# Queries packed two heads to a slot, and the first batch's key norms ahead of its query norms

### What does this kernel compute?

```python
x = x + _L0_attn_a_ref(_layernorm(x, axis=-1), Wq, Wkv, Wout)
...
q, k, v = (l2norm(q), l2norm(k), l2norm(v))
sim = jnp.einsum('bhid,bhjd->bhij', q, k)
attn = jnp.square(jax.nn.relu(sim))
out = jnp.einsum('bhij,bhjd->bhid', attn, v)
out = tanh_norm(out)            # tanh(n) * out / max(n, eps)
out = out.transpose(0, 2, 1, 3).reshape(b, n, h * d)
return out @ Wout
```

### What was edited?

The queries are packed as the keys are, two heads to a slot, so a batch has two banks (`q`, `k`) in place of three. From batch 1 on ScalarE copies the query bank once to `qp` and squares it there; GpSimd multiplies `qp` twice by a column of ones and zeros (`own`), which makes the tiles for the even groups and the odd groups with zero rows. For batch 0 ScalarE makes both from the bank, with the column as its scale. Batch 0's query squares move to GpSimd, and their sums join those of batch 2; `indp` gets a second half for them. TensorE makes batch 0's key sums ahead of the first score. Three filler transposes change their place and number.

```diff
-            group(0, 0)
-            group(0, 1)
+            keys(0)
             pe.wait_ge(cs("wpl"), 2)
-            group(0, 2)
-            fill_idle(4, "xT", 1)
+            queries(0)
+            keep_busy(6)
+            pair_sums(0)
             score(0)
+            transpose_norms(0)
             transpose_tokens(1)
-            pair_sums(0)
-            transpose_norms(0)
+            keep_busy(10)
...
-                if b < 2:
-                    fill_idle(4 if b == 0 else 8, "g", n, 0)
+                if b == 1:
+                    fill_idle(8, "q", n)
...
-                    for j in (0, 2, 1):
-                        group(n, j)
+                    queries(n)
+                    keys(n)
...
+            def wait_queries(b, g):
+                if b:
+                    pe.wait_ge(A("odd") if g % 2 else A("even"), b)
+                elif g % 2:
+                    pe.wait_ge(*freed("q", 0))
+                else:
+                    pe.wait_ge(A("even0"), 1)
...
-                pe.wait_ge(A("sqq"), 2 * (n + 1))
+                after(pe, A("sqq"), n)
+                if n == 2:
+                    pe.wait_ge(A("sq0"), 2)
                 pe.wait_ge(A("sqk"), n + 1)
...
+                if n == 2:
+                    for c in range(2):
+                        mm(PS[SLOT * c:SLOT * (c + 1), bank, 0:L], indp[:, 1, :], sq0[:, c, :], False, False)
...
-            def square_queries(n, k):
-                pool.wait_ge(*freed("g", n, 2 * k))
-                pool.wait_ge(*full("nb", n - 1))
-                g.tensor_tensor(qs[:, k, :], qk[:, n % 2, 2 * k, 0:L], qk[:, n % 2, 2 * k, L:2 * L], ALU.add).then_inc(A("qs"), 1)
-                pool.wait_ge(A("qs"), 2 * n + k + 1)
-                g.tensor_tensor(sqq[:, k, :], qs[:, k, :], qs[:, k, :], ALU.mult).then_inc(A("sqq"), 1)
...
+            def split_queries(n):
+                pool.wait_ge(*freed("q", n))
+                after(pool, A("S"), 2 * NG * (n - 1))
+                for par, done in ((EVEN, A("even")), (ODD, A("odd"))):
+                    mask = own[:, par // 2:par // 2 + 1].to_broadcast([P, 2 * L])
+                    g.tensor_tensor(qk[:, n % 2, par, :], qp[:, :], mask, ALU.mult).then_inc(done, 1)
...
             for b in range(B):
-                if b + 1 < B:
-                    square_queries(b + 1, 0)
                 if b + 2 < B:
                     inverse_deviation(b + 2)
                 if b + 1 < B:
-                    square_queries(b + 1, 1)
+                    split_queries(b + 1)
+                if b == 0:
+                    first_square_queries(0)
+                    first_square_queries(1)
+                if b == B - 3:
+                    prep_deviation(0)
                 if b:
                     output_norms(b - 1)
...
-                if b == B - 4:
-                    prep_deviation(0)
...
+            def keep_queries(n):
+                act.wait_ge(*full("q", n))
+                after(act, A("odd"), n - 1)
+                s.activation(qp[:, :], PS[:, bank_of("q", n), :], ACT.Copy).then_inc(free_of("q", n), 1)
+
+            def square_queries(n):
+                act.wait_ge(*freed("q", n))
+                act.wait_ge(*full("nb", n - 1))
+                s.activation(sqq[:, :, :].rearrange("p k l -> p (k l)"), qp[:, :], ACT.Square).then_inc(A("sqq"), 1)
...
                 relu_half(NG * b + 1, 0)
                 if more:
-                    keep_group(n, 0)
+                    keep_queries(n)
                 relu_half(NG * b + 1, 1)
...
                 if more:
-                    keep_group(n, 2)
-                    keep_group(n, 1)
+                    keep_keys(n)
+                    square_queries(n)
                     square_keys(n)
...
             tokens_low(0)
+            mark_own_rows()
+            token_stats(1)
             mark_pair_rows()
-            token_stats(1)
+            normalise(1)
             value_norms(0, 0)
-            first_square_queries(0)
             first_square_keys()
-            normalise(1)
             value_norms(0, 1)
-            first_square_queries(1)
+            pair_norms(0)
             squares(0)
-            pair_norms(0)
             tokens_low(1)
             first_scale_values()
```

More of the change, by code:

```diff
@@ L39 @@
 NQ = NG // 2 + 1
-WQ_G, WK_G = (0, 1, 4, 5), (2, 3)
-W_V = 2 * NQ * P
+EVEN, KEYS, ODD = 0, 1, 2
+W_Q, W_K, W_V = 0, 2 * P, 4 * P
 WA = W_V + H * DV
-FIRST_WEIGHTS = (("in_wv0", slice(W_V, W_V + 512)), ("in_wv1", slice(W_V + 512, WA)), ("in_wq0", slice(0, 4 * P)),
-                 ("in_wq1", slice(4 * P, W_V)))
+FIRST_WEIGHTS = (("in_wv0", slice(W_V, W_V + 512)), ("in_wv1", slice(W_V + 512, WA)), ("in_wk", slice(W_K, W_V)),
+                 ("in_wq", slice(W_Q, W_K)))
 WG0, WU0, WD0, WS0 = 0, NE * P, 2 * NE * P, 3 * NE * P
@@ L91, in late @@
         return list(names) if q >= 0 else []
-    order += [("v", 0, t, k) for t in range(2) for k in range(2)] + [("g", 0, j) for j in range(NQ)]
-    order += [("xT", 1), ("nb", 0), ("nt", 0)]
+    order += [("v", 0, t, k) for t in range(2) for k in range(2)] + [("k", 0), ("q", 0)]
+    order += [("nb", 0), ("nt", 0), ("xT", 1)]
     for b in range(B):
@@ L97, in attention_turns @@
         order += late(r, ("F", r, 2), ("F", r, 3)) + ([("pt", 0)] if b == B - 1 else [])
-        order += coming(n, ("g", n, 0), ("g", n, 2), ("g", n, 1)) + [("nb", n)]
+        order += coming(n, ("q", n), ("k", n)) + [("nb", n)]
         order += coming(n, ("v", n, 0, 0), ("v", n, 0, 1)) + [("nt", n)] + ([("px", 0)] if b == B - 2 else [])
@@ L178, in hybrid_layer @@
         ind = sb("ind", [P, 2, SLOT])
-        indp = sb("indp", [P, SLOT])
+        indp = sb("indp", [P, 2, SLOT])
         rowm = sb("rowm", [P, 1], I32)
@@ L183, in hybrid_layer @@
         rowg = sb("rowg", [P, 1])
+        rowp = sb("rowp", [P, 1], I32)
+        rowq = sb("rowq", [P, 1])
+        own = sb("own", [P, 2])
         sel = sb("sel", [P, 2, P], F32R)
@@ L226, in hybrid_layer @@
         Z = Sems(ctx, nc, "full0 full5 full6 full7 free0 free5 free6 free7")
-        ld = Sems(ctx, nc, "in_x0 in_x in_wv0 in_wv1 in_wq0 in_wq1 in_x1 in_wo in_wf0 in_wf1 in_wf2 in_wf3 in_wf4 in_wf5 in_wf6 in_wf7 in_sd in_gw in_wb in_bb zeroed")
-        cs = Sems(ctx, nc, "id0 id half floors rid ind0 indp0 ind indp rm rf rh rg sel fpad zero sel1 sdz wah wal wph wpl wfh wfl sdh sdl")
-        A = Sems(ctx, nc, "stats mv ve rstd xn xTh vraw sqv n2v nv n2o nbo qs sqq sqk rr vi vc0 vc vp S relu a av Oc sqO "
+        ld = Sems(ctx, nc, "in_x0 in_x in_wv0 in_wv1 in_wk in_wq in_x1 in_wo in_wf0 in_wf1 in_wf2 in_wf3 in_wf4 in_wf5 in_wf6 in_wf7 in_sd in_gw in_wb in_bb zeroed")
+        cs = Sems(ctx, nc, "id0 id half floors rid ind0 indp0 ind indp rm rf rh rg own sel fpad zero sel1 sdz wah wal wph wpl wfh wfl sdh sdl")
+        A = Sems(ctx, nc, "stats mv ve rstd xn xTh sqv n2v nv n2o nbo even0 even odd qs sq0 sqq sqk nq0 rq0 rr vi vc0 vc vp S relu a av Oc sqO "
                           "sr sr_half n th nmx rec f1 ff fhi f")
-        F = Sems(ctx, nc, "p_stats p_mv p_ve p_nm p_rstd p_sh p_xn p_x32 p_xl p_th p_sc p_gs p_g8 p_gr p_gm p_gsel p_ms p_m8 p_mr "
+        F = Sems(ctx, nc, "p_stats p_mv p_ve p_nm p_rstd p_sh p_xn p_x32 p_xl p_sc p_gs p_g8 p_gr p_gm p_gsel p_ms p_m8 p_mr "
                           "p_ws p_wsel p_winv p_comb wput bc0 bc1 bc2 bc3 bc4 bc5 G U silu t h hh hl hl_last hls dn oT oT_b")
-        M = Sems(ctx, nc, "m_stats m_mv m_ve m_nm m_rstd m_sh m_xn m_mx m_ls m_e m_es m_er m_w m_put m_get m_bs2")
+        M = Sems(ctx, nc, "m_stats m_mv m_ve m_nm m_rstd m_sh m_xn m_mx m_ls m_e m_es m_er m_w m_put m_get")
         fin_out = ctx.enter_context(nc.semaphore("out_written"))
@@ L259, in hybrid_layer @@
             qs = ab("qs", [P, 2, L])
+            qp = ab("qp", [P, 2 * L])
             sqq = ab("sqq", [P, 2, L])
@@ L289, in hybrid_layer @@
             rsA = ab("rsA", [P, 2])
+            sq0 = ab("sq0", [P, 2, L])
+            nq0 = ab("nq0", [P, 2, H])
         wa = Osb[:, :, :, :].rearrange("p a g l -> p (a g l)")[:, 0:WA]
@@ L464, in _ @@
             g.memset(ind[:, :, :], 0.0).then_inc(cs("ind0"), 1)
-            g.memset(indp[:, :], 0.0).then_inc(cs("indp0"), 1)
+            g.memset(indp[:, :, :], 0.0).then_inc(cs("indp0"), 1)
             g.memset(n2[:, :, :, :, :], NORM_EPS * NORM_EPS).then_inc(cs("floors"), 1)
@@ L477, in value_scales, with first_square_queries @@
                 g.tensor_tensor(by_group(vc, t), by_group(vi, t), key_norms(n, t), ALU.mult).then_inc(A("vc"), 1)
-            def square_queries(n, k):
-                pool.wait_ge(*freed("g", n, 2 * k))
-                pool.wait_ge(*full("nb", n - 1))
-                g.tensor_tensor(qs[:, k, :], qk[:, n % 2, 2 * k, 0:L], qk[:, n % 2, 2 * k, L:2 * L], ALU.add).then_inc(A("qs"), 1)
-                pool.wait_ge(A("qs"), 2 * n + k + 1)
-                g.tensor_tensor(sqq[:, k, :], qs[:, k, :], qs[:, k, :], ALU.mult).then_inc(A("sqq"), 1)
```

(120 more changed lines are left out.)

### Where does the old version spend its time?

The page is one execution under the profiler, slowest core; times in us unless marked ns, Lnnn a source line. Parts: engine busy times, 40 slices in busy tenths (PEclk is TensorE's granted clock), DMA queues, the critical chain, the costliest instruction groups (busy, mean ns, idle before and its releaser), DMA issues.

```text
span 532.5 us, 10360 instructions
## 1 busy us (share of the span) xinstructions
PE 516.5 (97%) x3334; PEld 390.5 (73%) x3334; DVE 416.2 (78%) x1001; ACT 371.9 (70%) x675; POOL 349.6 (66%) x311
## 2 busy tenths in 40 slices
PE   8798999999999999999999999999999999999997
PEld 7456567676757657778788788777778778788885
DVE  6767888889888787689578599598688687787765
ACT  5597978879788966464756955965965964855654
POOL 6756869696978684686467476566566655666563
PEclk9799999999999999999999999999999999999999
DMA  7500000101020001940671940940950970861930
GB/s 216 140 1 2 1 15 18 40 9 46 1 48 1 17 1 33 203 88 3 164 157 43 217 92 32 219 103 14 220 118 7 209 153 10 192 144 45 229 70 20
DMA packets 37269, 44.50 MB, mean 84 GB/s; under 512 B 5856, under 2 KB 20448, under 8 KB 37216
## 3 DMA queue, kind: packets, MB, share of 16 engines
q1 hardware_dynamic: 36944, 43.71, 35.7%
q10 hardware_dynamic: 272, 0.13, 0.1%
HBM read 40.68 MB, written 3.15 MB: 82 GB/s over the span
## 4 chain that ended last, share of the span: by engine, by line
PE 74%; POOL 13%; issue 6%; DVE 3%; ACT 2%; DMA 1%; SPq 1%; POOLq 0%; DVEq 0%; ACTq 0%
PE PS L1329 70%; POOL vi L473 4%; POOL sr L494 4%; POOL v L490 1%; POOL qs L482 1%; POOL sqq L484 1%; DVE aT L972 1%; PE PS L1492 1%; DMA wbc<-w_dram 1%; PE PS L1470 1%; DVE n L943 1%; PE PS L1634 1%; POOL rsA L458 1%; PE PS L1641 0%; ACT rl L642 0%
## 5 line engine op out<-in xcount | busy, mean ns | idle before, releaser
L579 POOL TENSOR_TENSOR hl<-hb,hh 128x512 fp32r<-128x512 f32 x127 | 164.7, 1298 | 122.5 <-ACT hh L807 121.7
L800 ACT ACTIVATE sil<-PS 128x512 f32<-128x512 f32 (+1 forms) x136 | 81.2, 597 | 73.3 <-PE PS L1329 71.7
L1194 DVE TENSOR_TENSOR PS<-sil,PS 128x512 f32<-128x512 f32 x128 | 88.3, 690 | 48.0 <-PE PS L1329 30.5
L807 ACT ACTIVATE hh<-hb 128x512 fp32r<-128x512 f32 x128 | 80.4, 628 | 34.7 <-DVE hb L1199 33.0
L1329 PE MATMUL PS<-fxh,wfl 128*128 128x512 f32 x264 | 104.2, 395 | 0.0
L1329 PE MATMUL PS<-fxh,wfh 128*128 128x512 f32 x264 | 104.0, 394 | 0.0
L1329 PE MATMUL PS<-fxl,wfh 128*128 128x512 f32 x264 | 103.9, 394 | 0.0
L1199 DVE TENSOR_TENSOR hb<-PS,wbc 128x512 f32<-128x512 f32 x128 | 88.5, 691 | 13.0 <-issue 5.0
L972 DVE SCALAR_TENSOR_TENSOR aT<-PS,rl 128x1024 f32<-128x1024 f32 x64 | 75.8, 1218 | 19.6 <-ACT rl L642 19.6
L642 ACT ACTIVATE rl<-PS 128x1024 f32<-128x1024 f32 x64 | 63.8, 1029 | 18.8 <-PE PS L1329 18.7
L1329 PE MATMUL PS<-aT,v 128*64 128x256 f32 x512 | 62.3, 385 | 0.0
(11 more groups left out here) (197 smaller groups left out, 888.0 us busy)
## 6 DMA issues: line engine op xcount, KB each, us to landing
wbc<-w_dram SPq DMA_DIRECT2D x48, 512.0 KB, 11.8
wbc<-w_dram SPq DMA_DIRECT2D x32, 128.0 KB, 2.9
wbc<-w_dram SPq DMA_DIRECT2D x16, 256.0 KB, 4.3
wfs<-wf_dram SPq DMA_DIRECT2D x32, 98.0 KB, 2.2
band_dram<-zero SPq DMA_DIRECT2D x16, 80.0 KB, 1.7
band<-band_dram SPq DMA_DIRECT2D x4, 320.0 KB, 3.1
Osb<-wa_dram SPq DMA_DIRECT2D x3, 256.0 KB, 3.3
X<-x_dram SPq DMA_DIRECT2D x1, 768.0 KB, 6.8
```

The costliest lines, as they stand in the source:

```text
L579: g.tensor_tensor(hl[:, n % RING, :], hb[:, n % RING, :], hh[:, n % RING, :].bitcast(F32), ALU.subtract).then_inc(F("hl"), 1)
L800: s.activation(sil[0:rows, n % 2, :], PS[0:rows, G0 + n % 2, :], ACT.Silu).then_inc(F("silu"), 1)
L807: s.activation(hh[:, n % RING, :], hb[:, n % RING, :], ACT.Copy).then_inc(F("hh"), 1)
L1194: v_.tensor_tensor(PS[:, bank, :], sil[:, n % 2, :], PS[:, bank, :], ALU.mult).then_inc(F("t"), 1)
```

### What were the times without the change?

| | us |
|---|---|
| median of 3 runs | 534.78 |
| lowest to highest | 533.85 to 535.94 |
| time of the profiled execution | 534.34 |
| its span | 532.5 |
| TensorE matmul busy in the span | 516.5 (97%) |
| VectorE, ScalarE, GpSimd busy | 416.2, 371.9, 349.6 |

### What did the forecast say?

The prediction took TensorE to set the pace in attention. Matmuls 4.3, query squares 1.2 and the start 2.0 summed to 7.5 us off 534.78, about 527.3; allowing for some loss in batch 1 it took 528.0, range 524.5 to 531.5 us.

### Faster or slower?

The edit saved 1.7% of the run time.

The changed kernel takes 525.51 us in the median (524.80 to 526.86), against 535.79 us for the kernel before in runs beside it: a ratio of 0.9825 (95% interval 0.981 to 0.9841), which is 9.4 us of 535.8 (8.5 to 10.2); the two medians alone stand 10.3 us apart. The profiled execution took 526.42 us, with a span of 524.6 us.

The account below looks back on a forecast made before the run.

Parts of the forecast that it names:

- Matmuls: TensorE, attention: 6 of 18 query and key matmuls fewer per batch, 0.12 us each; six batches give 4.3 us.
- batch 2 would give little back: Attention, batch 2: held by the value scales from GpSimd, so its removed matmuls return little time; left out of the six batches.
- Query squares on ScalarE: Ahead of one pair sum: GpSimd's squares hold TensorE 1.17 us; ScalarE makes them at equal load; 1.2 us in all.
- The start: Before the first attend: less VectorE work and earlier key norms bring it 2 us earlier; some may be lost in batch 1.
- dropped VectorE work: At the start: VectorE drops four operations of about 0.4 us, part of the 2.0 us there.
- earlier key norms: At the start: key norms no longer wait for query squares, part of the 2.0 us there.
- The loop through GpSimd: Output norms to scaled values, 16.0 us: shorter products use 0.7 of 1.6 us slack, so TensorE remains the limit.
- The masked copies: GpSimd: two copies of 512 columns replace four short operations at about equal cost; scores need them most of a batch later.
- the way to a slower kernel: Scores wait for GpSimd's masked copies: 1.5 us late in each of seven batches gives about 538 us; slower has chance 0.04.

### Why the prediction came close, and where its steps missed

The main cause of the gain, and about half of it, is that 6 of 18 query and key matmuls per batch are gone from TensorE, which set the pace. With 6 matmuls put back in each of batches 1 to 7, and all else as changed, the kernel took 530.13 us against 525.51: 4.6 of the 9.4 us (4.3 between runs at full clock). The forecast was 528.0 us, in a range of 524.5 to 531.5, from a sum of 527.3. Below, a step is the time from one batch's first attend (the product of scores and values) to the next batch's.

- Matmuls, 0.7 us for each of six batches, 4.3 us: right in mechanism, and in size as a whole. The plain steps fell from 24.50 to 23.77 us, and came back to 24.49 with the matmuls put back. What a matmul is worth was read from the distance of two starts, 0.12 us; its 0.28 us in the record would have given 1.7 us for a batch. The Trainium skill, in TensorE: Matmul & The Clock Gate, section Back-to-back issue gap, gives the gap of isolated warm matmuls as N/2.4 + 2.5 ns: an estimate of 109 ns for 256 columns. The trace has about 118, and it agrees to a tenth. In batch 1 the matmuls gave almost nothing where they went: the first attend of all now waits 0.59 us for the values that GpSimd scales.
- That batch 2 would give little back because GpSimd's value scales hold it: the step failed in its cause. In the kernel before those values are ready at 71.01 us and the attend starts at 72.14; the marked waits just before are for VectorE, 0.84 us twice. In the changed kernel they are ready at 66.26 us, with the attend at 68.57. The changed kernel's profile has a drop of the clock there that costs 1.5 us; without it the step would take about 23.7 us, an estimate from 25.19 and 1.5, against 24.05 before. So little came back, but for another reason: the sums of batch 0's query squares, which the change adds to this step, take 0.4 us of TensorE. With the six matmuls put back and no drop of the clock, the step took 24.41 us.
- Query squares on ScalarE, 1.2 us: right in size, with a cause that the prediction did not name. The step into batch 6 fell by 1.95 us, 0.73 of it matmuls, which leaves 1.2. But the old kernel with its squares left on GpSimd, and only four small operations for a later stage moved behind them, lost the same wait and ran 1.6 us faster (1.0 to 2.1). The squares were late in one batch because something that nobody was waiting for stood ahead of them in GpSimd's queue. Moving the squares was not needed; the change moves the four operations too, and the squares alone were not tried.
- The start, 2.0 us from dropped VectorE work and earlier key norms: the step that failed most. The first attend came 3.7 us earlier, and the clock explains 1.9 of it, for which the prediction has no term. Before, TensorE was busy for about half of the time from 14 to 18 us, and was granted half its clock from 18 until about 23.6 us. Filler transposes alone, in the old order, kept the clock at 1.0, moved the first attend by 1.9 us and the time by 2.8 us (1.8 to 3.8). The other 1.8 us is an earlier start of batch 1's projections: 19.60 in the changed kernel, 21.36 in the old one with these fillers. Its cause stays open between VectorE's dropped operations, which the prediction named, and four filler transposes that the change removed and that stood ahead of the second group's scores. The key norms, which the prediction also named, bring nothing that can be measured: with their order put back the first attend moved by 0.1 us and the time was 526.11 us.
- The loop through GpSimd, from the sums of one batch's outputs to the scaled values of the next, would still close, with 0.9 us to spare: right, 138.99 against the attend at 139.87 us. The masked copies, which make the queries' tiles with zero rows, took 1.0 us each and ended 11 us ahead of their reader, so the way to a slower kernel did not open.

The three single changes (matmuls, the place of the four operations, the clock) give 4.6 + 1.6 + 2.8 = 9.0 of 9.4 us. That this comes so near is in part luck: each part is known to half a microsecond or a whole one, the 1.8 us of earlier projections are not among them, and the drop of the clock and the added sums work against them. The forecast gain was 2.5 us too small, about what the clock at the start was worth.

### What carries over to other kernels?

On an engine that sets the pace, count removed instructions by the distance of their starts, and check the period of a stage, not the share of the chain: a loop of another engine that ends level with it can fill the chain and cost almost nothing. Where one repetition of a loop waits and the others don't, look for the extra item that stands in the queue in that repetition alone. Before the gain of a reordered start is put down to its order, read the granted clock there; fillers in the old order tell the two apart.

### What did the runs show of the hardware?

In the kernel before, TensorE's granted clock was 1.00 until 16 us, 0.70 on the mean from 16 to 18, and 0.50, the lower of its two levels (1.2 and 2.4 GHz), from 18 to 22. Ahead of that TensorE was busy for 0.93 of 2 us from 14 to 16 and for 0.97 from 16 to 18, with no marked wait above 1.62 us. In the profiled run of the changed kernel the clock fell between 64 and 66 us; marked waits for VectorE of 0.92 and 0.83 us stand close together before it. There 256-column matmuls started every 0.21 us in place of 0.12, which cost 1.5 us. Such waits were not followed by a drop each time: in its profile the kernel before has two of 0.84 us in the same place, with the clock at 1.00. That long waits between matmuls let TensorE go cold is what the Trainium skill says in TensorE: Matmul & The Clock Gate, section Loop structure matters more than you think; here the waits ahead of both drops were short.

GpSimd's powers were dear for their size: 128x16 took 2.9 us and 128x32 5.4 us, while a masked copy of 128x512 took 1.04 us.
